# Gate of the expert router: one plain fp32 copy of the transposed rows in place of rounded part and remainder

### What does this kernel compute?

```python
xn = layernorm(x)
attn = windowed_attention(xn)                  # 64-row windows, 16 heads
scores = (xn_flat @ Wg.T).T                    # 8 x 8192, the gate
top_vals, token_idx = top_k(scores, 1024)      # per expert
token_w = softmax(top_vals)
y = expert_mlp(xn_flat[token_idx]) * token_w   # silu(x W1) * (x W3), then W2
out = x + attn + scatter_add(y at token_idx)
```

### What was edited?

ScalarE copies each transposed slice a second time, unrounded, into a new tile `xt_f32`, right after the rounded copy; the remainder on VectorE waits for that copy. The gate multiplies `xt_f32` slice by slice, one matmul in each of the four column groups, four in place of eight. The first transposed slice goes to the bank of Q, and the Q projection waits for the slices one by one. In SBUF, `above`, `ties`, `upto` and `exps` become views of `xt_f32`, and three of the four partial sums of the gate are loaded into other spare tiles.

```diff
-        gate_s, above, ties, upto, exps = (sb(n, [P, T]) for n in ("gate_s", "above", "ties", "upto", "exps"))
+        gate_s, xt_f32 = sb("gate_s", [P, T]), sb("xt_f32", [P, KC, T])
+        above, ties, upto, exps = (xt_f32[:, k, :] for k in range(KC))
...
-        V_BANK, P_BANK, X_BANK, G_BANK = (5, 6, 7, 5), (6, 7, 5, 6), (7, 5, 6, QB), 5
+        V_BANK, P_BANK, X_BANK, G_BANK = (5, 6, 7, 5), (6, 7, 5, 6), (QB, 7, 5, 6), 5
...
                 for k in range(KC):
                     act.wait_ge(xt_mm, KC * c + k + 1)
                     nc.scalar.activation(xt_hi[:, k, :], ps[:, X_BANK[k], :], ACT.Copy).then_inc(xt_hi_ready, 1)
+                    if k == 0 and (not isinstance(c, int) or c >= 1):
+                        act.wait_ge(gate_mm, c)
+                    nc.scalar.activation(xt_f32[:, k, :], ps[:, X_BANK[k], :], ACT.Copy).then_inc(xt_f32_ready, 1)
...
-                    if k < 3 and (not isinstance(c, int) or c >= 2):
-                        pe.wait_ge(out_ready, TT * (c - 2) + k + 2)
-                    if k == 3 and (not isinstance(c, int) or c >= 1):
+                    if k == 0 and (not isinstance(c, int) or c >= 1):
                         pe.wait_ge(q_ready, G * c)
+                    if k >= 1 and (not isinstance(c, int) or c >= 2):
+                        pe.wait_ge(out_ready, TT * (c - 2) + k + 1)
...
             def gate(c):
+                pe.wait_ge(xt_f32_ready, KC * (c + 1))
                 pe.wait_ge(xt_ready, KC * (c + 1))
-                for k in range(0, KC, 2):
-                    for j in range(4):
-                        x_part = (xt_hi, xt_lo)[j % 2][:, k + j // 2, :].bitcast(F32)
-                        i = nc.tensor.matmul(ps[32 * j:32 * (j + 1), G_BANK, :], wg[:, k + j // 2, :], x_part,
-                                             start=(k == 0), stop=(k == KC - 2))
+                for k in range(KC):
+                    i = nc.tensor.matmul(ps[32 * k:32 * (k + 1), G_BANK, :], wg[:, k, :], xt_f32[:, k, :], start=True, stop=True)
                 i.then_inc(gate_mm, 1)
...
-            def project_q(s, g):
+            def project_q(s, g, c=None):
...
                 for k in range(KC):
+                    if c is not None:
+                        pe.wait_ge(xt_ready, KC * c + k + 1)
...
-                pe.wait_ge(xt_ready, KC * (c + 1))
-                project_q(s, 0)
+                project_q(s, 0, c)
...
                     dve.wait_ge(xt_hi_ready, KC * c + k + 1)
+                    dve.wait_ge(xt_f32_ready, KC * c + k + 1)
                     nc.vector.tensor_tensor(xt_lo[:, k, :], ps[:, X_BANK[k], :], xt_hi[:, k, :].bitcast(F32),
```

### What did one profiled run look like?

One profiled execution on the slowest core, in us unless ns is written; L12 is line 12 of the kernel. 1 busy time (PEld: TensorE's weight loads), 2 busy tenths in 40 slices (PEclk: granted clock), 3 DMA queues, 4 the chain that ended last, 5 costly groups with the idle time before them and its releaser, 6 DMA issues. The chain is left out here.

```text
span 2242.8 us, 34361 instructions
## 1 busy us (share of the span) xinstructions
PE 2150.2 (96%) x13619; PEld 1699.4 (76%) x13619; DVE 1196.8 (53%) x1838; ACT 714.9 (32%) x1096; POOL 518.7 (23%) x309
## 2 busy tenths in 40 slices
PE   7999999999999999977599999999999999999998
PEld 5777777777777777755378888888888888888886
DVE  6666666667666666677863344333344343443311
ACT  3233333233333333344333323222233222323221
POOL 2332333333323333331211202112111121111111
PEclk9999999999999999998699999999999999999999
DMA  6112222121122221211043314233132332233311
GB/s 211 40 39 76 76 75 76 42 73 58 57 76 75 75 66 49 75 39 57 1 141 94 94 48 113 56 75 94 44 106 56 84 94 50 91 74 75 75 19 19
DMA packets 65745, 159.16 MB, mean 71 GB/s; under 512 B 5564, under 2 KB 5948, under 8 KB 65692
## 3 DMA queue, kind: packets, MB, share of 16 engines
q1 hardware_dynamic: 51356, 124.93, 16.6%
q0 software_dynamic: 14336, 33.56, 8.4%
HBM read 107.09 MB, written 51.31 MB: 71 GB/s over the span
## 5 line engine op out<-in xcount | busy, mean ns | idle before, releaser
L53 PE MATMUL ps_e<-xgt_hi,w_hi 128*128 128x512 f32 x1024 | 404.4, 395 | 2.8 <-DVE xgt_lo L1403 2.8
L55 PE MATMUL ps_e<-xgt_hi,w_lo 128*128 128x512 f32 x1024 | 399.2, 390 | 0.0
L54 PE MATMUL ps_e<-xgt_lo,w_hi 128*128 128x512 f32 x1024 | 399.0, 390 | 0.0
L1423 DVE TENSOR_TENSOR hm<-ps_e,silu 128x512 f32<-128x512 f32 x128 | 88.5, 692 | 527.3 <-PE ps_e L55 526.6
L53 PEld LDWEIGHTS ps_e<-xgt_hi,w_hi 128*128 128x128 f32 x1024 | 192.4, 188 | 41.0 <-DVE xgt_lo L1403 3.0
L55 PEld LDWEIGHTS ps_e<-xgt_hi,w_lo 128*128 128x128 f32 x1024 | 192.5, 188 | 40.6
L54 PEld LDWEIGHTS ps_e<-xgt_lo,w_hi 128*128 128x128 f32 x1024 | 192.8, 188 | 38.0
L163 POOL DMA_INDIRECT x_in<-xn_rows,idx x64 | 74.7, 1167 | 617.9 <-issue 230.7
L53 PE MATMUL ps<-xt_hi,wqk_hi 128*128 128x512 f32 x512 | 212.2, 414 | 4.0 <-DVE xt_lo L874 4.0
L433 ACT ACTIVATE q_sb<-ps,qk_bias 128x512 f32<-128x512 f32 x64 | 44.0, 687 | 528.7 <-PE ps L55 528.7
L1293 ACT ACTIVATE h_hi<-hm 128x512 fp32r<-128x512 f32 x128 | 80.9, 632 | 392.5 <-DVE hm L1423 392.5
(11 more groups left out here) (167 smaller groups left out, 3787.0 us busy)
## 6 DMA issues: line engine op xcount, KB each, us to landing
xn<-in_w SPq DMA_DIRECT2D x48, 512.0 KB, 3.3
raw<-in_w SPq DMA_DIRECT2D x48, 512.0 KB, 3.3
xn_rows<-xn SPq DMA_DIRECT2D x16, 1024.0 KB, 5.2
x_res<-in_x SPq DMA_DIRECT2D x16, 1024.0 KB, 5.2
out_rows<-x_res SPq DMA_DIRECT2D x16, 1024.0 KB, 4.3
x_in<-in_x SPq DMA_DIRECT2D x15, 1024.0 KB, 7.8
x_res<-in_wqk SPq DMA_DIRECT2D x3, 512.0 KB, 6.3
x_in<-in_x SPq DMA_DIRECT2D x2, 512.0 KB, 3.8
```

The costliest lines, as they stand in the source:

```text
L53: nc.tensor.matmul(out, w_hi, x_hi, start=start, stop=False)
L54: nc.tensor.matmul(out, w_hi, x_lo, start=False, stop=False)
L55: return nc.tensor.matmul(out, w_lo, x_hi, start=False, stop=stop)
L1423: v.tensor_tensor(hm[:, m % 2, :], ps[:, 2 * (m % 2) + 1, :], silu[:, m % 2, :], ALU.mult).then_inc(hm_ready, 1)
```

### What were the times without the change?

| | before |
|---|---|
| time, median of 3 runs | 2242.33 us (2240.72 to 2243.92) |
| profiled execution, its time | 2244.61 us |
| span of the profile | 2242.8 us |
| TensorE matmul busy | 2150.2 us (96%) |
| VectorE busy | 1196.8 us (53%) |
| ScalarE busy | 714.9 us (32%) |
| GpSimd busy | 518.7 us (23%) |

### Faster or slower?

The edit cost 0.64% of the run time.

The changed kernel takes 2256.40 us (median of 4 runs, 2255.06 to 2256.92) against 2241.52 us before: ratio 1.0064, 95% interval 1.0047 to 1.0082. It is slower by about 15 us, although TensorE's busy time fell from 2150.2 to 2138.3 us.

The account below looks back on a forecast made before the run. The prediction took the chain through ScalarE's copies, VectorE and the softmax to k_diag as the bound, not TensorE's gate. 14 chunks at +0.9 us (12.6), first +2, last -1 gave +13 or 14: 2255 us, range 2241 to 2264.

Parts of the forecast that it names:

- the shorter gate: Gate ahead of the scores in each chunk: shortened alone, it would gain only about 0.1 us, since scores wait for VectorE.
- the chain to k_diag: ScalarE copies, VectorE remainders, last head group's softmax, VectorE's half of k_diag: no spare time, scores about 0.9 us later.
- two steps of the gate: Gate on TensorE: four whole-slice matmuls in place of eight remove two steps of four, 0.87 us a chunk.
- the finer wait ahead of the Q projection: Q projection waiting slice by slice: worth 0.3 us, but off the chain to k_diag.
- The first chunk, +2 us: First chunk, outside the 14 chunks of the loop: about +2 us, with ScalarE twice as long.
- the last, -1: Last chunk, whose gate comes ahead of the projection: about -1 us.
- The loop's term: 14 chunks of the loop at +0.9 us each: 12.6 us slower.
- The terms at its ends: First chunk about +2 us and last chunk about -1 us, added to the loop's 12.6 us.

### Why the prediction held, and where it missed

**The main cause.** The change made the kernel slower, 2256.40 us against 2241.52, because the plain copies on ScalarE stand between the rounded copies, and VectorE's remainders wait for them. That delays VectorE by about 1 us a chunk, and the delay runs through the softmax of the last head group to VectorE's half of k_diag, for which the next scores on TensorE wait. The fourth remainder ends 4.82 us after the chunk's first rounded copy starts, where it ended after 3.75. With the four copies moved behind the rounded copies, and behind the remainders that read the same banks, all other work kept, the kernel took 2240.37 us (before, in the same runs: 2242.71). The Trainium skill, "PSUM — Partial Sum Buffer", section "PSUM bank collisions raise a hardware error", states that no two engines may access one bank in the same partitions at once, two reads included; no run here shows a collision, since in every kernel the two reads of a bank are ordered. What the runs show is that the order can be chosen: remainder ahead of plain copy cost nothing, plain copy ahead of remainder cost 15 us.

**That the shorter gate would gain next to nothing: right.** The prediction read it from the 0.21 us between the end of VectorE's half of k_diag and the start of the scores. With the gate cut to four matmuls, the remainder's share left out and no plain copies, the kernel took 2241.79 us (before: 2242.71 in the same runs, no difference that can be told). With the eight matmuls put back into the changed kernel it took 2257.41 us, no different from 2256.40. The gate's length was not on the path in either kernel, although TensorE was busy 96% of the span before.

**That the chain to k_diag has no spare time and passes on 0.9 us a chunk: right in size, but the chain had 0.15 us to spare.** From the first rounded copy to the end of k_diag it is 13.12 us before and 14.03 after, 0.91 more; a chunk takes 0.92 us more (65.37 against 64.45). The remainders are 1.07 us later; the rest was lost ahead of the exponential. In the kernel before, the exponential did not start right behind GpSimd's subtraction (719.44 + 1.91 = 721.35) but at 721.52, behind ScalarE's own copies of the transposed probabilities, `pt_diag` (720.30 + 1.20 = 721.50):

```profile
719.44 1.91 POOL L377 TENSOR_TENSOR s_sb<-s_sb,s_max 128x1024 f32<-128x1024 f32 x1 [5.13 <-DVE s_max L895]
720.30 1.20 ACT L441 ACTIVATE pt_diag<-ps 64x512 f32<-64x512 f32 x2
```

In the changed kernel the exponential waits for GpSimd. So the scaling is 1.06 us late and the exponential 0.92.

With VectorE's half of k_diag taken out of this chain, that is, written ahead of the sums of the softmax, the changed kernel took 2228.69 us. This excludes the form of the gate, its bank and the copies as such as causes of the 1.86 us for which TensorE stood idle ahead of the scores.

**That two steps of the gate, 0.87 us, are saved: right.** With VectorE's half of k_diag written ahead of the sums, the scores started 1.72 us after the gate's start with eight matmuls (the kernel before, 2238.41 us), which is four steps of 0.43, and 0.96 us with four (the changed kernel, 2228.69 us). Two steps are 0.86 us; 0.10 us of it was lost to the wait for ScalarE's half of k_diag. In the changed kernel as it stands the saving reached nothing.

**That the finer wait ahead of the Q projection is off the chain: right for the changed kernel, but it has a way to the chain.** The 0.29 us of waiting there are gone, but the transposes of the probabilities now wait 0.21 us for the scaled scores, so that the gate starts 12.94 us after the chunk's transposes (719.81 to 732.75), against 12.86 before. With the plain copies moved behind, the transposes of the probabilities come 7.90 us after the chunk's transposes (8.26 before), ScalarE's copies of `pt_diag` are done sooner, and the exponential starts 8.81 us after the first rounded copy in place of 8.96. That is the 0.15 us by which that kernel's chunk is shorter than before. It is read from the traces; the finer wait was not tried alone.

**The first chunk, +2 us, and the last, -1: wrong, both small.** The transposes ahead of the second chunk start at 66.12 us after and 66.41 before, so the 2 us are not there. The 0.29 us say nothing: with only VectorE's order in later chunks changed, the kernel before had them at 65.03. Why the copies cost nothing in the first chunk was not tried. In the last chunk the gate stands ahead of the Q projection and waits for the last remainder; TensorE idles for 1.59 us there, against 0.43 before, which is more than the shorter gate saves. From the last transposes of the attention to the first of the experts it is 164.75 us after and 164.20 before: +0.55.

**The sum.** In the profiled executions: first chunk -0.29, 14 chunks +12.84 (981.25 - 66.12 less 968.70 - 66.41), last chunk and selection of rows +0.55, experts -1.5 (1108.4 against 1109.9 us from their first transposes to the end), which makes 11.6, the difference of the spans. The prediction had +12.6, +2, -1 and nothing for the experts. The loop's term carries the result. The terms at its ends were guesses: they were off by -2.3, +1.5 and -1.5 us, together -2.2, so the sum of 13.6 us is 2 us above what the profiles show. The medians differ by 14.9 us, 3.3 more than the two profiled executions, and the profile before is of an execution of 2244.61 us, above all the others (2240.3 to 2243.92). So it is in part luck that 2255 us lies within 1.4 us of the median.

### What carries over to other kernels?

When work is moved from the busiest engine to an idle one, ask what stands behind the new work in that engine's order, and in the order of the engine that waits for it: ScalarE was 32% busy, and 2 us of copies a chunk still cost 15 us of kernel. A cut on an engine that is busy 96% of the time is worth nothing where the next instruction starts just behind another engine's result; compare the two starts, not the idle time. The Trainium skill, "Perfetto Trace Analysis", section "Optimization Strategy", advises to find the gap on the engine, the semaphore it waits on, and to make that dependency start sooner; the runs agree: one line moved on VectorE took the changed kernel from 2256.40 to 2228.69 us.

### What did the runs show that was not expected?

**Idle time in the profile understates a wait.** Before, TensorE's idle time ahead of the scores reads 0.16 us, yet with VectorE's half of k_diag written earlier in that kernel the scores came 0.34 us sooner after the gate's start. Rows of matmuls overlap in the trace (the gate's start 0.43 us apart and last 0.59), so the start-to-start distance is the better measure.

**The experts start at different clocks.** Busy time and granted clock by stretches around the experts' first transposes, before and then after. The columns are stretch, us, busy us and instructions of PE, PEld, DVE, ACT and POOL, then granted clock (1.00 is 2.4 GHz), DMA share and GB/s.

```profile
1112.90:1132.90 20.00, 13.79 (x95) 10.63 (x92) 15.81 (x23) 0.02 (x1) 4.23 (x4) 0.69 0.19 53
1132.90:1152.90 20.00, 17.19 (x90) 13.77 (x91) 11.55 (x13) 10.39 (x14) 3.97 (x4) 0.91 0.66 227
```

```profile
1126.00:1146.00 20.00, 13.83 (x87) 10.59 (x85) 15.62 (x23) 0.04 (x1) 4.23 (x4) 0.68 0.19 53
1146.00:1166.00 20.00, 17.19 (x103) 13.89 (x104) 11.74 (x14) 10.84 (x15) 4.04 (x4) 1.00 0.72 236
```

In the 20 us ahead of the experts TensorE is busy 13.79 and 13.83 us, at a mean clock of 0.69 and 0.68, between its two levels of 1.2 and 2.4 GHz. The 20 us behind that are wholly at 2.4 GHz after, but have a mean of 0.91 before. The longer experts of before (1109.9 against 1108.4 us) go with it. It is so in all seven profiles: in four the mean of these 20 us is 0.91 and the experts take 1109.5 to 1109.9 us, in three it is 1.00 and they take 1108.3 to 1108.4. Why the clock differs was not tried; the stage's own work is the same in both kernels.
